# Late expert weights in one burst, and block tiles spread over the expert stage

### What does this kernel compute?

```python
x = x + tanh(g_xattn[0]) * xattn(layernorm(x), ctx_1024, W, b)      # x [8, 256, 256], ctx [8, 120, 256]
x = x + tanh(g_ffn[0]) * ffn(layernorm(x), expert_sel, keys, values)

def ffn(x, expert_sel, keys, values):           # 64 experts, keys [64, 256, 128], values [64, 128, 256]
    xf = x.reshape(-1, 256)
    sel = sigmoid(xf @ expert_sel.T)
    sel_val, sel_idx = top_k(sel, 4)
    gates = zeros((N, 64)).at[arange(N)[:, None], sel_idx].set(sel_val)
    h = einsum('nd,kde->nke', xf, keys)
    scores = relu(h) * gates[:, :, None]
    return einsum('nke,kev->nv', scores, values)
```

### What does the change do?

The 24 late experts' weights are asked for in six transfers of 1 MB as soon as the attention's last products are done, ahead of the waits for the scatters, in place of 18 transfers of 256 and 512 KB between the gathers. The plain tiles that stand alone go from 40 to 14; the other 60 form five groups of twelve, each with two q tiles. The register loads of SyncE and VectorE follow the groups. Numbers of tiles, q tiles and buffers stay.

```diff
-    ALONE = 40
-    MIXED = "eeqeeqeeeqeeqeeqe" * 2
-    GROUPS = 2
+    ALONE = 14
+    MIXED = "eeeqeeeeeqee" * 5
+    GROUPS = 5
...
-            def weights(n):
-                sp.dma_start(keys_sb[:, n * C:(n + 8) * C, :], k_src[:, n * C:(n + 8) * C, :]).then_inc(weights_in, 16)
-                sp.dma_start(values_sb[:, n:n + 8, :], v_src[:, n:n + 8, :]).then_inc(weights_in, 16)
+            def weights(n, landed):
+                sp.dma_start(keys_sb[:, n * C:(n + 8) * C, :], k_src[:, n * C:(n + 8) * C, :]).then_inc(landed, 16)
+                sp.dma_start(values_sb[:, n:n + 8, :], v_src[:, n:n + 8, :]).then_inc(landed, 16)
...
             def turn_alone(first):
-                at_rows = rows_at(alone_rows[0:1, first:first + R], R)
-                for u in range(R):
+                count = min(R, ALONE - first)
+                at_rows = rows_at(alone_rows[0:1, first:first + count], count)
+                for u in range(count):
                     if u % 2 == 0:
                         buffer_free(At((first + u) // 2))
                     load_last(first + u, at_rows[u])
-
-                    n = first + u - R
-                    if n >= 0 and n % 3 < 2 and n // 3 * 2 + n % 3 < LATE // 4 * 3:
-                        late_weights(n // 3 * 2 + n % 3)
...
-            sp.wait_ge(r_first, 1)
             sp.wait_ge(padded, 16 * E // FE)
             sp.wait_ge(a_S, T)
             sp.wait_ge(a_O, T)
+            for n in range(E - LATE, E, 8):
+                weights(n, late_in)
+            sp.wait_ge(r_first, 1)
             for n in range(RB):
                 sp.wait_ge(scattered[n], 16 * K * len(range(n, T, RB)))
```

More of the change, by code:

```diff
@@ L90, in flamingo_block @@
     assert R == PAIRS * V and TILES % 2 == 0 and REST % PAIRS == 0 and Q * (QUADS + REST * V) >= UNITS
-    assert ALONE + MIXED.count("e") == E and E - LATE >= ALONE and ALONE % R == 0 and MIXED[:2] == "ee"
+    assert ALONE + MIXED.count("e") == E and E - LATE >= ALONE and ALONE % 2 == 0 and MIXED[:2] == "ee"
     assert MIXED == MIXED[:len(MIXED) // GROUPS] * GROUPS
@@ L360, in _ @@
             v_src = values.rearrange("e f d -> f e d")
-            def weights(n):
-                sp.dma_start(keys_sb[:, n * C:(n + 8) * C, :], k_src[:, n * C:(n + 8) * C, :]).then_inc(weights_in, 16)
-                sp.dma_start(values_sb[:, n:n + 8, :], v_src[:, n:n + 8, :]).then_inc(weights_in, 16)
+            def weights(n, landed):
+                sp.dma_start(keys_sb[:, n * C:(n + 8) * C, :], k_src[:, n * C:(n + 8) * C, :]).then_inc(landed, 16)
+                sp.dma_start(values_sb[:, n:n + 8, :], v_src[:, n:n + 8, :]).then_inc(landed, 16)
             for n in range(0, E - LATE, 8):
-                weights(n)
+                weights(n, weights_in)
             sp.wait_ge(padding_ok, 2)
@@ L743, in _ @@
                     if n == ALONE // 2:
-                        pe.wait_ge(late_in, 16 * 3 * LATE // 4)
+                        pe.wait_ge(late_in, 16 * 2 * LATE // 8)
                     pe.wait_ge(e_Tc, n + 1)
@@ L1190, in _ @@
                             dve.wait_ge(weights_in, 16 * 2 * (E - LATE) // 8)
-                            dve.wait_ge(late_in, 16 * 3 * LATE // 4)
+                            dve.wait_ge(late_in, 16 * 2 * LATE // 8)
                             dve.wait_ge(r_table, TABLE)
```

### Where does the old version spend its time?

The page is one execution under the profiler, slowest core; times in us unless marked ns, Lnnn a source line. Parts: engine busy times, 40 slices in busy tenths (PEclk is TensorE's granted clock), DMA queues, the critical chain, the costliest instruction groups (busy, mean ns, idle before and its releaser), DMA issues.

```text
span 264.5 us, 4536 instructions
## 1 busy us (share of the span) xinstructions
PE 205.6 (78%) x1314; PEld 163.8 (62%) x1314; DVE 133.2 (50%) x502; ACT 104.5 (39%) x295; POOL 138.8 (52%) x156
## 2 busy tenths in 40 slices
PE   7967996977976735708978978999999999309775
PEld 6844765655644422507867867998888897108554
DVE  4367368896888776002121211355544643246566
ACT  2355288866868640001534434433324332100110
POOL 4004254777777777720577766777656666600000
PEclk9995699997999555656999999999999999856968
DMA  5999999999999952326999999666555531269995
GB/s 155 263 282 318 358 333 332 359 344 330 296 256 304 319 158 104 111 60 183 281 369 375 375 306 354 199 205 187 163 161 147 149 99 56 82 220 409 374 413 193
DMA packets 45711, 66.03 MB, mean 250 GB/s; under 512 B 5589, under 2 KB 30955, under 8 KB 45680
## 3 DMA queue, kind: packets, MB, share of 16 engines
q1 hardware_dynamic: 37388, 46.68, 57.7%
q0 software_dynamic: 6624, 16.82, 18.4%
q10 hardware_dynamic: 1668, 2.17, 2.3%
HBM read 38.31 MB, written 28.64 MB: 253 GB/s over the span
## 4 chain that ended last, share of the span: by engine, by line
PE 40%; DMA 15%; DVE 12%; SPq 10%; issue 9%; POOL 7%; ACT 6%; POOLq 0%; DVEq 0%; ACTq 0%
DMA keys_sb<-y_rows 8%; POOL x_slots L502 7%; PE bank L718 7%; PE bank L709 6%; PE bank L724 6%; SPq L386 5%; DMA rows<-x_slots 5%; PE bank L703 4%; PE bank L543 4%; SPq L376 3%; DVE xs L1232 2%; PE bank L635 2%; PE bank L730 2%; SPq L400 2%; DVE xs L1036 1%
## 5 line engine op out<-in xcount | busy, mean ns | idle before, releaser
L511 POOL DMA_INDIRECT y_rows<-rows,by_place x74 | 73.1, 987 | 43.9 <-ACT rows L936 25.9
L502 POOL DMA_INDIRECT x_slots<-rows,pos_i x64 | 62.9, 983 | 47.5 <-DVE pos_i L1019 25.3
L936 ACT COPY rows<-bank 128x512 f32<-128x512 f32 x37 | 21.7, 587 | 59.2 <-PE bank L724 52.7
L1164 DVE TENSOR_SCALAR shared<-bank 128x256 f32<-128x256 f32 x37 | 15.7, 424 | 55.7 <-PE bank L709 49.3
L709 PE MATMUL bank<-xT,keys_sb 128*128 128x128 f32 x256 | 35.6, 281 | 0.3 <-ACT xT L930 0.3
L703 PE MATMUL bank<-ident,rows 128*128 128x128 f32 x148 | 23.6, 285 | 14.6 <-DMA rows<-x_slots 14.6
L724 PE MATMUL bank<-values_sb,shared 128*128 128x256 f32 x128 | 34.4, 385 | 0.0
L930 ACT COPY xT<-bank 128x512 f32<-128x512 f32 x37 | 21.7, 590 | 29.7 <-PE bank L703 29.7
L709 PEld LDWEIGHTS bank<-xT,keys_sb 128*128 128x128 f32 x256 | 32.1, 195 | 0.6 <-ACT xT L930 0.5
L703 PEld LDWEIGHTS bank<-ident,rows 128*128 128x128 f32 x148 | 17.9, 145 | 21.9 <-issue 11.5
L724 PEld LDWEIGHTS bank<-values_sb,shared 128*128 128x128 f32 x128 | 21.5, 191 | 3.4 <-issue 2.1
(11 more groups left out here) (143 smaller groups left out, 340.0 us busy)
## 6 DMA issues: line engine op xcount, KB each, us to landing
x_slots<-values_sb SPq DMA_DIRECT2D x4, 2056.0 KB
rows<-x_slots SPq DMA_DIRECT2D x64, 128.5 KB
keys_sb<-y_rows SPq DMA_DIRECT2D x16, 512.0 KB, 5.8
values_sb<-in_L_ffn_values SPq DMA_DIRECT2D x5, 1024.0 KB, 12.6
keys_sb<-in_L_ffn_keys SPq DMA_DIRECT2D x6, 512.0 KB
values_sb<-in_L_ffn_values SPq DMA_DIRECT2D x12, 256.0 KB
xs<-in_x SPq DMA_DIRECT2D x8, 256.0 KB, 8.7
out<-xs ACTq DMA_DIRECT2D x7, 256.0 KB, 6.4
```

Source lines behind the costliest of these rows:

```text
L502: pool.indirect_dma_start(x_slots, bass.IndirectOffsetOnAxis(ap=pos_i[:, t * K + k:t * K + k + 1].bitcast(U32), axis=0), rows[:, t % RB * ...
L511: pool.indirect_dma_start(y_rows, bass.IndirectOffsetOnAxis(ap=result_at[:, t:t + 1], axis=0), y_sb[:, t % R, :], None, bounds_check=last_ ...
L936: act.copy(y_sb[:, n:n + 2, :], pY(bank_of).rearrange("p (u d) -> p u d", u=2)).then_inc(e_y, 1)
```

### How long did it take before?

| | us |
|---|---|
| measured, median of 3 runs | 265.72 |
| the profiled execution's own time | 266.38 |
| its span | 264.5 |
| busy: TensorE / VectorE / ScalarE / GpSimd | 205.6 / 133.2 / 104.5 / 138.8 |
| scatter of tokens, GpSimd, 64 times | 62.9 |
| scatter of results, GpSimd, 74 times | 73.1 |

### Faster or slower?

New time over old: 0.9956, so close to no change.

| | before | after |
|---|---|---|
| median | 265.14 us (42 runs) | 263.98 us (42 runs) |
| lowest to highest | 263.36 to 268.89 | 261.48 to 267.23 |
| ratio after to before | | 0.9956, 95% interval 0.9938 to 0.9974 |

The change takes 1.2 us, or 0.44%, where 5.5 us were forecast.

The account below looks back on a forecast made before the run. The prediction took GpSimd's scatters, 1.28 us a tile, to set the stage, with 9.6 us lost waiting for TensorE. Sum: 265.7 - 7.5 (waits recovered) + 2 (later start) = 260.2 us, range 256.5 to 265.0.

Parts of the forecast that it names:

- even placing of the block tiles: Expert stage: twelve tiles with two block tiles take TensorE 15.9 us and GpSimd 15.4, nearly level; gain 7.5 us.
- 9.6 us that result scatters spent waiting for TensorE: Result scatters: the stage took 104.6 us where 74 scatters at 1.28 us need 95.
- That early part: Early share of the 9.6 us, where transfers are the limit: DMA share 1.09 at 140 to 145 us.
- the late part: Late share of the 9.6 us: TensorE busy 35.50 of 35.50 us, GpSimd 22.92, because block tiles stand together there.
- the late start: Start of the expert stage: last scatter and first gathers share the DMA engines with the late weights, about 2 us later.
- the burst would run until 117 to 120 us: Behind the attention: 6.3 MB at 240 to 270 GB/s takes 23 to 26 us from about 94.
- the strongest way to a slower kernel: Weights still run at 120, last scatter lands 4 us later, gathers queue 4 us, balance yields only 2: 271.5 us.
- A smaller term: TensorE in the expert stage: a block tile adds some 1.35 us, an estimate from its keys and values.

### Why the gain came out at a fifth of the forecast

**The main cause.** The burst returns most of what it wins. Taking the late weights from between the gathers closes TensorE's gaps: from its first transposes to its last product the expert stage went from 106.4 to 100.1 us. But the burst is still filling the DMA engines (share 1.04 from 113 to 120 us, 0.31 before) when the last token scatter wants them; that scatter, for which every gather waits, lands after 5.92 us in place of 2.60, and the stage starts late, by 2.6 us in these traces.

Leaving the late weights out altogether shows both sides. By the ratios the kernel is then faster than before by 1.8% with the new order and by 2.2% with the old, 4.8 and 5.8 us of the 265.28 that it took on that chip; with the burst in, the same two orders gain 0.5 and 0.6%, 1.3 and 1.5 us. So the burst gives back about 4 of the 5 to 6 us; the intervals are some 2 us to either side without the weights, and 1 us with them. The traces put the loss at about 3 us or a little more: from the start of the last token scatter to TensorE's first transposes 10.29 and 10.78 us pass with the burst, 7.36 and 7.00 without late weights, 7.06 before the change.

The sum by the two traces of before and after, 5.4 us won on the result scatters and 3.3 lost on the landing, is 2.1; measured were 1.2. Single executions do not settle the rest: these two differ by 3.0 us of span, also because the last token scatter started 0.63 us earlier in the second.

The Trainium skill ("Trainium Kernel Development and Optimization", Key Constraints) says that transfers asked for from different engines' queues all run on the same 16 DMA engines and interleave. The traces agree: the token scatters are GpSimd's and the weights SyncE's, and the landing went from 2.60 to 5.92 us.

**The step that failed: even placing of the block tiles was to level TensorE and GpSimd.** The prediction counted 9.6 us that result scatters spent waiting for TensorE, took them for a loss that the even order, with the weights moved, recovers but for about 2 us, and so expected 7.5. The order shows no gain: with the old order and the burst the ratio to before is 0.9943 (0.9897 to 0.9989), with the new order and the burst 0.995 (0.9918 to 0.9983); without late weights the two orders take 260.08 and 260.80 us; and TensorE's stage lasts 99.9 to 100.1 us in all four. TensorE does the same products in either order and goes through them without a gap (55.00 of 55.00 us busy from 165 to 220 us, before the change too). GpSimd's 74 scatters at 1.28 us need 95 us, TensorE 100. The waits of GpSimd late in the stage were slack of the engine that was not the limit, and in the changed kernel its result scatters still wait 4.5 us (99.25 less 74 x 1.28). That the buffers between the two hold the swings is inferred from TensorE's lack of gaps.

What could be won were TensorE's gaps between 125 and 165 us: 5.14 of their 5.43 us stood ahead of transposes that waited for gathers, and the burst wins these. (The rest of the 6.3 us by which the stage became shorter shows as TensorE's busy time, 100.94 us against 99.77 for the same 772 products, about 0.2 us for each of the five gaps; what makes it was not followed.) That early part the prediction had in its 9.6 us, with the transfers as its reason; the late part was the mistake. Its own rows had it: from 190 to 225.5 us of the kernel before, TensorE was busy for 35.50 of 35.50 us, and no order of the same work shortens that.

The new order even leaves more to do at the end. From TensorE's last product to the end of the last result scatter 5.3 to 5.6 us pass with the new order and 4.5 to 4.9 with the old, since four scatters start after that product in place of three.

The Trainium skill ("Perfetto Trace Analysis", Optimization Strategy) says that a kernel whose most contended engine changes over time may be improved by interleaving those regimes. No gain from it is measured here: without late weights the old and the new order differ by 0.7 us, inside both intervals, and the old is the faster.

**The term that was mis-sized: the late start.** 2 us were set down for sharing the engines with the last scatter and the first gathers. The mechanism was right, and all of it fell on the scatter: 3.3 us on its landing, while the way from there to the first transposes stayed (4.37 us, before 4.46). That the burst would run until 117 to 120 us was right at its upper end: the DMA share is 0.99 from 118 to 120 us and 0.49 from 120 to 122. What the prediction named as the strongest way to a slower kernel, a scatter landing 4 us late, happened in good part; the second half of it, gathers queueing another 4 us, did not, and the gaps won back kept the kernel on the faster side.

**A smaller term.** A block tile was taken to cost TensorE 1.35 us more than a plain one. Six tiles with one of them now take 8.2 us (GpSimd waits for a result at 204.41, 212.63 and 220.84 us), and three plain pairs, at the 2.19 us that the keys of two pairs lay apart before, 6.6: it costs 1.6 us.

**What stays open.** How the loss falls with the burst's size. Half the burst, on the new order, gave a ratio of 0.9883 with an interval of 0.9808 to 0.9958, which holds both a full and a slight recovery. Open as well is by which way the late weights held up the gathers before the change: by filling the DMA engines (share 1.01 from 125 to 165 us) or by standing between them on SyncE's queue. Moving or leaving out the transfers takes both away, and no run separates them.

### What carries over to other kernels?

An engine without a gap in a stretch sets the end of that stretch; waits of another engine for it are slack, and reordering the same work cannot shorten the sum as long as the buffers between the two hold the swings. A stretch in which the DMA engines are little used is free for a large transfer only up to the last small one there that something waits for: ask whether the burst has ended by then, and charge its extra landing time to the start of what follows. An experiment that leaves the moved work out altogether estimates the most that any placing of it can win, here about 5 us, and is worth having before the placing is tuned.

### What did the runs show of the hardware?

GpSimd's pace of indirect scatters did not suffer from the full DMA engines, only their landing did. The last two token scatters of before, and of after, stand at the same distance:

```profile
111.90 0.97 POOL L502 DMA_INDIRECT x_slots<-rows,pos_i  x1 [0.30 <-issue]
113.18 0.97 POOL L502 DMA_INDIRECT x_slots<-rows,pos_i  x1 [0.30 <-issue]
```

```profile
111.28 0.97 POOL L491 DMA_INDIRECT x_slots<-rows,pos_i  x1 [0.30 <-issue]
112.55 0.97 POOL L491 DMA_INDIRECT x_slots<-rows,pos_i  x1 [0.30 <-issue]
```

That is 0.97 us and 0.30 us between, at a DMA share of 1.05 from 105 to 113 us as at 0.28 before. So the slowdown does not show in these rows of GpSimd, only in the chain of waits behind them, where the landing took 5.92 us in place of 2.60.

A request for 1 MB on SyncE's queue can hold the queue for long: in the timeline of SyncE after the change (start us, us, instruction) the last two of the values' transfers take over 6 us each to issue while the engines are full (DMA share 1.06 from 98 to 106 us, 1.04 from 108 to 114.3).

```profile
98.06 1.48 SPq L363 DMA_DIRECT2D keys_sb<-in_L_ffn_keys  x1
99.58 6.19 SPq L364 DMA_DIRECT2D values_sb<-in_L_ffn_values  x1
105.98 2.03 SPq L363 DMA_DIRECT2D keys_sb<-in_L_ffn_keys  x1
108.05 6.24 SPq L364 DMA_DIRECT2D values_sb<-in_L_ffn_values  x1
```

Here nothing waits for it, since the queue is free at 114.29 us and the scatters that SyncE then waits for land at 118.47; what it costs ahead of a transfer that something waits for was not measured.
